# Transition scaled on VectorE, normalisation shifts on GpSimd, and a new order of the work

## The edit

The scaling of the transition matrix goes from GpSimd (one operation for the pair) to VectorE (one `tensor_scalar` per graph). The shift of each normalisation goes from VectorE (one operation) to GpSimd (a product with -1, and a product with the inverse deviation). The order of stages is changed on all four engines, and two waits are added that guard buffers.

```diff
--- before.py
+++ after.py
@@ -106,6 +106,8 @@
         stats = [sb(f"stats{n}", [N, G, 6]) for n in range(4)]
         moments = [sb(f"moments{n}", [N, G, 2]) for n in range(4)]
         var_eps = [sb(f"var_eps{n}", [N, G]) for n in range(4)]
+        mean_neg = [sb(f"mean_neg{n}", [N, G]) for n in range(4)]
+        minus_one = sb("minus_one", [N, G])
         shift = [sb(f"shift{n}", [N, G]) for n in range(4)]
         rstd = [sb(f"rstd{n}", [N, G]) for n in range(4)]
         normed = [sb(f"normed{n}", [N, G, D]) for n in range(4)]
@@ -211,9 +213,9 @@
         pair_loaded = [sem(f"pair_loaded{k}") for k in range(SLOTS)]
         late_loaded = [sem(f"late_loaded{k}") for k in range(SLOTS)]
         stored = sem("stored")
-        stats_done, moments_done, var_done, rstd_done, shift_done, normed_done = (
+        stats_done, moments_done, mean_neg_done, var_done, rstd_done, shift_done, normed_done = (
             [sem(f"{name}_done{n}") for n in range(4)]
-            for name in ("stats", "moments", "var", "rstd", "shift", "normed"))
+            for name in ("stats", "moments", "mean_neg", "var", "rstd", "shift", "normed"))
         r_mean_done = [sem(f"r_mean_done{g}") for g in range(G)]
         r_squares_done, r_var_eps_done, r_rstd_done = (
             sem("r_squares_done"), sem("r_var_eps_done"), sem("r_rstd_done"))
@@ -531,6 +533,7 @@
             def turn_h3(s, k):
                 if s.on(k):
                     pe.wait_ge(normed_done[3], s.n(k))
+                    pe.wait_ge(x2_done, s.n(1))
                     blocks(h3T_ps, of_pair(normed[3])).then_inc(h3T_ready, 1)
 
             def zb(s, k, g):
@@ -554,39 +557,39 @@
 
             def step(s):
                 qkv(s, 2, 1)
+                output(s, 3, 1)
                 y2(s, -1, 0)
                 y2(s, -1, 1)
-                output(s, 3, 1)
                 mean_k(s, 2, 0)
                 mean_k(s, 2, 1)
+                propagate(s, 0, 0)
                 score_rows(s, -1)
-                propagate(s, 0, 0)
                 propagate(s, 0, 1)
                 weight_rows(s, 2)
                 conv2(s, 1, 0)
                 gram(s, -1)
                 conv2(s, 1, 1)
+                turn_h0(s, -2)
                 conv1(s, 0, 0)
+                turn_t(s, -1)
                 propagate2(s, 1, 0)
-                turn_t(s, -1)
                 propagate2(s, 1, 1)
                 conv1(s, 0, 1)
-                turn_r(s, 0, 0)
                 y1(s, -1, 0)
                 turn_h3(s, 2)
                 y1(s, -1, 1)
+                turn_r(s, 0, 0)
                 turn_r(s, 0, 1)
-                turn_h0(s, -2)
                 zb(s, 2, 0)
                 zb(s, 2, 1)
+                y0(s, -1, 0)
                 turn_h2(s, 1)
-                y0(s, -1, 0)
                 y0(s, -1, 1)
+                output(s, 2, 0)
                 qkv(s, 1, 0)
-                output(s, 2, 0)
 
             prepare_l0()
-            pe.wait_ge(consts, 8)
+            pe.wait_ge(consts, 9)
             steps(pe, step, {1: prepare_l1})
 
 
@@ -772,28 +775,28 @@
                     last.then_inc(x4_relu_done, 1)
 
             def step(s):
+                norm0(s, -2)
                 qkv_part(s, 2)
                 norm1(s, 0)
+                out_relu(s, 3)
+                aT_part(s, 1)
                 y2_part(s, -1)
-                out_relu(s, 3)
                 leaky_scores(s, -1)
                 ph_part(s, 0)
                 score_exp(s, -1)
                 weight_exp(s, 2)
-                norm0(s, -2)
                 gm_part(s, -1)
                 tT_part(s, -1)
                 r_relu(s, 0, 0)
                 norm3(s, 2)
+                h3T_part(s, 2)
                 r_relu(s, 0, 1)
-                h3T_part(s, 2)
+                y1_part(s, -1)
                 rT_part(s, 0, 0)
-                y1_part(s, -1)
+                rT_part(s, 0, 1)
                 norm2(s, 1)
-                rT_part(s, 0, 1)
-                aT_part(s, 1)
+                zb_part(s, 2)
                 h2T_part(s, 1)
-                zb_part(s, 2)
                 r_squares(s, 0)
                 h0T_part(s, -2)
 
@@ -849,33 +852,25 @@
                 dve.wait_ge(weights_hi, W3)
                 rest(w3_lo[:], w3_f, w3_hi[:]).then_inc(weights_done, 1)
 
-            def norm_stats(layer, src, count):
-
+            def norm_stats(s, k, layer, src):
+
+                count = s.n(k)
                 for g in range(G):
                     last = dve.bn_stats(stats[layer][:, g], src[:, g])
                 last.then_inc(stats_done[layer], 1)
                 dve.wait_ge(stats_done[layer], count)
+                if s.past(k + 1):
+                    dve.wait_ge(shift_done[layer], s.n(k + 1))
                 dve.memset(held[:], 0.0)
                 for g in range(G):
                     last = dve.bn_aggr(moments[layer][:, g], stats[layer][:, g])
                 last.then_inc(moments_done[layer], 1)
 
-            def norm_shift(s, k, layer):
-
-                if s.on(k):
-                    scale, ready = (rstd_deg, rstd_deg_done) if layer == 3 else (rstd[layer], rstd_done[layer])
-                    dve.wait_ge(moments_done[layer], s.n(k))
-                    dve.wait_ge(ready, s.n(k))
-                    dve.scalar_tensor_tensor(out=shift[layer][:], in0=moments[layer][:, :, 0], scalar=-1.0,
-                                             in1=scale[:], op0=ALU.mult, op1=ALU.mult)\
-                       .then_inc(shift_done[layer], 1)
-
-
             def stats0(s, k):
                 if s.on(k):
                     x4_slot = s.slot(k, SLOTS)
                     dve.wait_ge(pair_loaded[x4_slot], s.loads(k))
-                    norm_stats(0, x_in[:, x4_slot], s.n(k))
+                    norm_stats(s, k, 0, x_in[:, x4_slot])
 
             def degrees(s, k):
                 if s.on(k):
@@ -964,6 +959,13 @@
                     dve.wait_ge(row_sum_done, s.n(k))
                     dve.reciprocal(row_inv[:], row_sum1[:]).then_inc(row_inv_done, 1)
 
+            def transition(s, k):
+                if s.on(k):
+                    dve.wait_ge(row_inv_done, s.n(k))
+                    for g in range(G):
+                        last = dve.tensor_scalar(trans[:, g], alpha[:, g], row_inv[:, g:g + 1], None, ALU.mult)
+                    last.then_inc(trans_done, 1)
+
             def y1_rest(s, k):
                 if s.on(k):
                     dve.wait_ge(y1_hi_done, s.n(k))
@@ -982,7 +984,7 @@
             def stats1(s, k):
                 if s.on(k):
                     dve.wait_ge(x1_done, s.n(k))
-                    norm_stats(1, x1, s.n(k))
+                    norm_stats(s, k, 1, x1)
 
             def ph_rest(s, k):
                 if s.on(k):
@@ -1029,7 +1031,7 @@
             def stats2(s, k):
                 if s.on(k):
                     dve.wait_ge(x2_done, s.n(k))
-                    norm_stats(2, x2[:, s.slot(k, 2)], s.n(k))
+                    norm_stats(s, k, 2, x2[:, s.slot(k, 2)])
 
             def h2T_rest(s, k):
                 if s.on(k):
@@ -1076,7 +1078,7 @@
             def stats3(s, k):
                 if s.on(k):
                     dve.wait_ge(x3_done, s.n(k))
-                    norm_stats(3, x3[:, s.slot(k, 2)], s.n(k))
+                    norm_stats(s, k, 3, x3[:, s.slot(k, 2)])
 
             def h3T_rest(s, k):
                 if s.on(k):
@@ -1095,11 +1097,9 @@
                 stats1(s, 0)
                 h0T_rest(s, -1)
                 incidence(s, -1)
-                norm_shift(s, -2, 0)
-                norm_shift(s, 0, 1)
+                stats0(s, -3)
+                scores(s, -1)
                 edge_sizes(s, -1)
-                scores(s, -1)
-                stats0(s, -3)
                 weights(s, 2)
                 degrees(s, 2)
                 y2_rest(s, -1)
@@ -1108,24 +1108,23 @@
                 alphas(s, -1)
                 row_sums(s, -1)
                 softmax(s, 2)
-                node_sizes(s, -1)
+                transition(s, -1)
                 sum3(s, 2)
                 yp_whole(s, 1)
                 stats3(s, 2)
+                node_sizes(s, -1)
                 r_scaled(s, 0, 0)
                 tT_rest(s, -1)
                 sum2(s, 1)
-                norm_shift(s, 2, 3)
                 r_scaled(s, 0, 1)
                 stats2(s, 1)
                 h3T_rest(s, 2)
-                norm_shift(s, 1, 2)
+                y1_rest(s, -1)
                 rT_rest(s, 0, 0)
-                y1_rest(s, -1)
                 rT_rest(s, 0, 1)
                 aT_rest(s, 1)
+                zb_rest(s, 2)
                 h2T_rest(s, 1)
-                zb_rest(s, 2)
                 sum1(s, -1)
 
             steps(dve, step, {-2: prepare_l0, -1: prepare_bias, 1: prepare_l1})
@@ -1139,10 +1138,11 @@
             pool.memset(eps_ln[:], LN_EPS).then_inc(consts, 1)
             pool.memset(minus_half[:], -0.5).then_inc(consts, 1)
```

(36 more changed lines are left out.)

## What the kernel has to compute

```python
def reference(x, adj, ...):
    h = jnp.maximum(_layernorm(x, axis=-1), 0.0)
    x = x + _L0_gnn_ref(h, adj, ...)
    h = jnp.maximum(_layernorm(x, axis=-1), 0.0)
    x = x + _L1_gnn_ref(h, adj, ...)      # hypergraph convolutions, layer norm between
    h = jnp.maximum(_layernorm(x, axis=-1), 0.0)
    x = x + _L2_gnn_ref(h, adj, ...)      # w * v, w a softmax over nodes
    h = jnp.maximum(_layernorm(x, axis=-1), 0.0)
    x = x + _L3_gnn_ref(h, adj, ...)      # mean over neighbours, linear, relu
    return x

def _L0_gnn_ref(X, A, Wv, bv, aw, ab, Wk, bk):
    ...
    alpha_matrix = A * jnp.exp(e)
    transition = alpha_matrix / (jnp.sum(alpha_matrix, axis=-1, keepdims=True) + 1e-12)
    ...
    for k in range(Wk.shape[0]):
        H = H + Xk @ Wk[k] + bk[k]
        Xk = jnp.einsum('bij,bjd->bid', transition, Xk)
    return jax.nn.relu(H)
```

## Baseline

| what | value |
|---|---|
| time, median of 3 runs | 1589.91 us (1589.58 to 1591.74) |
| the profiled execution: time, span | 1591.46 us, 1589.7 us |
| mean granted TensorE clock, share of full speed | 0.986 |
| busy: TensorE matmuls (PE), weight loads (PEld) | 1510.3 us (95%), 1420.1 us (89%) |
| busy: VectorE (DVE), ScalarE (ACT), GpSimd (POOL) | 1276.4 us (80%), 1068.8 us (67%), 637.1 us (40%) |
| TensorE's share of the chain that ended last | 62% |

### One profiled run, no edit

One profiled execution on the slowest core, in us unless ns is written; L12 is line 12 of the kernel. 1 busy time (PEld: TensorE's weight loads), 2 busy tenths in 40 slices (PEclk: granted clock), 3 DMA queues, 4 the chain that ended last, 5 costly groups with the idle time before them and its releaser, 6 DMA issues.

```text
span 1589.7 us, 33271 instructions
## 1 busy us (share of the span) xinstructions
PE 1510.3 (95%) x11164; PEld 1420.1 (89%) x11164; DVE 1276.4 (80%) x4431; ACT 1068.8 (67%) x2695; POOL 637.1 (40%) x1164
## 2 busy tenths in 40 slices
PE   3699999999999999999999999999999999999984
PEld 3689999999999999999999999999999999999974
DVE  3578888888888888888888888888888888888862
ACT  2467677676777767767677676776776767777652
POOL 1234344344444434434434443443443444444331
PEclk9899999999999999999999999999999999999996
DMA  3110110111111011011011101101101111110000
GB/s 142 34 34 31 48 41 31 47 48 35 37 48 41 31 48 41 31 48 46 27 46 48 41 31 48 41 32 47 41 32 47 48 36 36 48 41 21 21 14 14
DMA packets 29257, 64.40 MB, mean 41 GB/s; under 512 B 3360, under 2 KB 11808, under 8 KB 29088
## 3 DMA queue, kind: packets, MB, share of 16 engines
q1 hardware_dynamic: 29088, 62.28, 11.6%
HBM read 45.49 MB, written 16.78 MB: 39 GB/s over the span
## 4 chain that ended last, share of the span: by engine, by line
PE 62%; DVE 23%; issue 7%; ACT 6%; DMA 0%; POOL 0%; POOLq 0%; SPq 0%; ACTq 0%; DVEq 0%
PE psum L341 14%; PE psum L342 14%; PE psum L343 14%; PE psum L375 6%; PE psum L493 4%; DVE shift L869 4%; PE psum L458 4%; ACT normed L625 3%; DVE yp L1012 3%; DVE ph_lo L808 3%; ACT h3T_hi L596 2%; DVE w_soft L1060 2%; DVE x L1068 2%; DVE w_nmax L1052 2%; DVE alpha L953 2%
## 5 line engine op out<-in xcount | busy, mean ns | idle before, releaser
L341 PE MATMUL psum<-wk_hi,h0T_hi 128*128 128x256 f32 (+1 forms) x768 | 229.4, 299 | 15.7 <-DVE h0T_lo L808 14.8
L342 PE MATMUL psum<-wk_lo,h0T_hi 128*128 128x256 f32 (+1 forms) x768 | 218.9, 285 | 0.0
L343 PE MATMUL psum<-wk_hi,h0T_lo 128*128 128x256 f32 (+1 forms) x768 | 218.6, 285 | 0.0
L1156 POOL TENSOR_TENSOR rstd<-var_eps,minus_half 128x2 f32<-128x2 f32 x256 | 177.6, 694 | 20.0
L625 ACT ACTIVATE normed<-x,shift,rstd 128x256 f32<-128x256 f32 x256 | 139.8, 597 | 50.2 <-DVE shift L869 50.2
L341 PEld LDWEIGHTS psum<-wk_hi,h0T_hi 128*128 128x128 f32 x768 | 146.8, 191 | 17.4 <-DVE h0T_lo L808 16.1
L1151 POOL TENSOR_TENSOR var_eps<-moments,eps_ln 128x2 f32<-128x2 f32 x256 | 50.4, 197 | 266.7 <-DVE moments L860 266.7
L341 PE MATMUL psum<-w_hi,h3T_hi 128*128 128x256 f32 x512 | 150.7, 294 | 5.5 <-DVE h3T_lo L808 3.6
L1213 POOL TENSOR_TENSOR x<-x_relu,x 128x512 f32<-128x512 f32 x64 | 82.0, 1282 | 182.2 <-ACT x_relu L770 182.2
L341 PE MATMUL psum<-w_hi,rT_hi 128*128 128x256 f32 x512 | 155.0, 303 | 0.0
L375 PE MATMUL psum<-ident,normed 128*128 128x128 f32 x768 | 121.1, 281 | 28.8 <-ACT normed L625 28.7
(11 more groups left out here) (153 smaller groups left out, 5318.3 us busy)
## 6 DMA issues: line engine op xcount, KB each, us to landing
pair_in<-in_pairs SPq DMA_DIRECT2D x64, 512.0 KB, 3.6
out_x<-x SPq DMA_DIRECT2D x64, 256.0 KB, 2.0
aT_late<-in_pairs SPq DMA_DIRECT2D x64, 128.0 KB, 3.5
x<-in_w SPq DMA_DIRECT2D x2, 512.0 KB, 9.2
wk_f<-in_wk SPq DMA_DIRECT2D x1, 770.0 KB, 6.8
w_f<-in_w SPq DMA_DIRECT2D x1, 512.0 KB, 8.6
v_sb<-in_wqkv SPq DMA_DIRECT2D x1, 384.0 KB, 9.6
wv<-in_wv SPq DMA_DIRECT2D x1, 256.0 KB, 3.7
```

The costliest lines, as they stand in the source:

```text
L341: pe.matmul(dst, lh, rh, start=first, stop=False)
L342: pe.matmul(dst, lh, rl, start=False, stop=False)
L343: last = pe.matmul(dst, ll, rh, start=False, stop=n == len(terms) - 1)
L1156: pool.tensor_tensor(rstd[layer][:], var_eps[layer][:], minus_half[:], ALU.pow)\
```

## On the chip

Run time went down by 2.7%.

The changed kernel takes 1547.09 us (median of 4, 1545.35 to 1549.35) against 1590.83 us before: a ratio of 0.9726, 95% interval 0.9709 to 0.9742.

What follows compares the result with a forecast made beforehand. The prediction took TensorE to bound the kernel and counted one gap of about 0.35 us in 64 steps, 22 us, so 1590 - 22 = 1568 us. It predicted 1567 us, range 1554 to 1584.

Steps and rivals of the forecast that it cites:

- TensorE bounds the kernel: In one loop step of 23.40 us TensorE is busy 23.17, VectorE 19.75, GpSimd 9.89; only TensorE's standstills or less work win time.
- the gap in front of the transposes of h2: On TensorE each step, behind normalisation 2's shift on VectorE: 0.31 us lost, about 0.35 with the slow start; 22 us over 64 steps.
- The sum was this one gap: Whole kernel: 1590 - 22 = 1568 us, the 22 us coming only from the gap at the transposes of h2.
- yp would come earlier: VectorE, by the durations: four shifts leave, w_soft (0.61 us) should shrink, two scalings of perhaps 0.2 us come; no gain counted.
- TensorE is busy 23.17 of 23.40 us: Mid-run stretch of one step: time can only be won where TensorE stands still or has less to do; matrix work unchanged.
- The change takes the gap out twice over: At h2: the shift goes to GpSimd ahead of its 1.29 us addition, and turn_h2 is issued about 1.2 us later.
- What is added lies beside the path: GpSimd gets eight small operations of some 0.2 us per step, VectorE two scalings of perhaps 0.2 us each; neither delays the path.
- an estimated half microsecond: Transposed transition, behind node_sizes and the copy of gm: about half a microsecond of slack before y1 wants it.
- the feared wait of y1: Strongest way to slower: node_sizes delays gm's and the transition's copies, y1 waits some 0.7 us per step; 45 us added, about 1613.
- Filling and draining move a few microseconds: Start and end of the pipeline: may move the time a few microseconds either way.

## Looking back

### Why the prediction was right in kind and wrong in size

The main cause of the gain is that the shift of normalisation 2 no longer runs on VectorE, where it stood until GpSimd's long addition was over. With the four shifts moved alone, the kernel before fell from the 1589.65 us timed beside it to 1565.57; with this one shift put back into the whole change, the kernel rose from 1547.09 to 1566.06 us. The rest of the 43.7 us comes from a second wait in each step, which the prediction left out.

- **TensorE bounds the kernel, and the gap in front of the transposes of h2 is the shift's.** Right. The price, about 0.35 us in 64 steps or 22 us, was near the 24.1 us measured for the shifts alone.
- **The sum was this one gap.** This is the step that failed. A second gap in each step was left out: TensorE waited 0.24 us in front of propagate2 for its input yp, which VectorE makes, and the first matmul behind that wait cost 0.10 us more than it does without one. In the kernel before, this wait hardly shows as idle TensorE (1.2 us in all), because the records of the matmuls before it, of 0.40 us at starts 0.23 us apart, reach into it; it shows in the starts, 0.47 us instead of 0.23, and in the weight loads, which waited 32.5 us for yp in 62 steps. The prediction said that yp would come earlier and gave that no price. With the shifts moved and turn_t, the transposes of the transition, put ahead of propagate2, 1551.07 us are reached: 14.5 us less than with the shifts alone, for work that fills this second wait.
- **TensorE is busy 23.17 of 23.40 us, so little more than the gap can be won.** That reading set the range too high, at 1554 us and up. The step fell by 0.65 us with the same matmuls, and TensorE is now busy for the whole of a stretch of 22.90 us. Busy time by modelled ends is no floor; the spacing of the starts is nearer to one.
- **The change takes the gap out twice over, by the shift and by the later turn_h2.** Half right. The shift alone closes it with turn_h2 in its old place. The later turn_h2 without the shift's move closes the gap in front of h2 but leaves the stall on VectorE, which then delays the rest of y1 (the low part that VectorE subtracts), and TensorE loses 0.30 us per step at y0 instead: 0.20 in front of it and 0.10 in its first matmul.
- **What is added lies beside the path.** Right. The small operations on GpSimd took 0.19 to 0.20 us each. The transposed transition was ready 0.6 us before y1 wanted it, against an estimated half microsecond, so the feared wait of y1 did not come. The scaling on VectorE took 0.48 us for both graphs and w_soft fell from 0.61 to 0.16 us, so little changed: this move alone gave 4.1 us, and putting it back in the finished kernel gave 1546.58 us, no difference.
- **Filling and draining move a few microseconds.** Right in size: 4.8 us won at the start, 0.5 lost at the end.

The two gaps are not independent, which the prediction did not have. Moving turn_t alone took 0.22 us out of TensorE's work ahead of the gap in front of h2 and left the time at 1591.04 us: TensorE lost 0.20 us of them again, on the way there and in front of it. In every step TensorE met the chain that ends in the stalled shift (VectorE's list and the GpSimd addition it waits out), and that chain was the later. Only with the stall gone does an earlier TensorE count.

The stall itself stands in the records. The shift reads moments and deviations from SBUF. In the kernel before, 63 of 256 shifts ran beside the 1.29 us addition and took 0.81 to 1.14 us, ending on average 0.02 us after it; the other 193 took 0.15 to 0.16 us. Issued together with the addition, as in the changed kernel with this shift put back, the shift took 1.29 us. The Trainium skill, page "SBUF — State Buffer", section "Who interferes with whom", states that a VectorE instruction with two SBUF inputs contends with a GpSimd instruction that reads SBUF, and that the order of issue decides which of the two blocks. The trace agrees: in the kernel before, the addition was issued at 787.00 us and the shift, blocked for 0.98 us, at 787.33.

What stays open is what the lead of yp in the change is owed to. Counted from the transposes of the weights, which release VectorE's list to yp, yp is ready after 4.64 us instead of 5.11, and propagate2 starts after 5.60 us instead of 5.16. The first goes with node_sizes, which stood ahead of yp on VectorE for 0.47 us and now stands behind it; the second mostly with turn_h0, which now stands ahead of propagate2 on TensorE with some 0.35 us. By these numbers either would give yp a lead, but neither was tried alone. Why the first matmul behind a wait is slower by 0.10 us is not shown either.

### What to carry to other kernels

Look for gaps of the full engine in the spacing of its starts, and in the waits of its weight loads, not in its busy share alone. Price every wait in a step, and ask which of them the others hide behind: a wait that another engine's list sets swallows all savings ahead of it, and the first thing to remove is the wait that sets the step. A tiny operation on VectorE with both inputs in SBUF should not be issued beside a long GpSimd operation where another engine waits for it: here 0.15 us became 0.98 us.

### What the runs showed of the hardware that was not expected

The collision does not vanish with the change, it moves: with the shift gone from that place, the rest of aT, both inputs in SBUF, falls beside GpSimd's additions, and its median went from 0.415 to 1.068 us. TensorE shows no gap for it: the matmuls that read it (`psum<-zb,aT`) start 0.12 us behind the one before them, as they did before. With the shift put back in its old place, the median is 0.409 us again. The rows that VectorE shows for a blocked operation count as busy time, so its busy share cannot tell a stall from work.
